# Attention heads gathered into dense rows for the projection, and queries kept a second time by columns

## The edit

Heads of the first four pairs are copied by SyncE's queue from the slots of `oT` into `heads`, 128 rows with one image of every group of two in each half. The projection then takes one 128-row matmul per tile for these four pairs and 64-row ones for the last two; the weights and the place of the bias follow. Queries are emptied a second time, column by column, into `qa` buffers that are free at that time, and the column position terms read them there. In the first chunk ScalarE alone empties the fills of xT; GpSimd's copies of the one-hot rows wait for the first chunk's normed x; the sixth pair's scaling stands in the first score steps of the next chunk instead of between the fills.

```diff
@@ -60,6 +60,7 @@
     return n + n % 2
 
 
+DENSE = 4
 MAX_ROWS = tiles_bound(2, E) * P
 
 
@@ -91,7 +92,7 @@
         self.eid = sb("eid", [1, MAX_ROWS // P], I32)
         self.wqk = sb("wqk", [KC, 2, 2 * C])
         self.wv = sb("wv", [KC, 2, C])
-        self.wo = sb("wo", [P, PAIRS, C])
+        self.wo = sb("wo", [P, 1 + PAIRS - DENSE, C])
         self.qkb = sb("qkb", [P, QKT])
         self.vb = sb("vb", [T, C])
         self.rel8 = sb("rel8", [P, 2, GRID, P])
@@ -281,7 +282,8 @@
     reads |= {4 * DUOS: 3 * DUOS - 1, NF - DUOS: 4 * DUOS - 1}
     EARLY = 3 * DUOS
     FROM = STEPS - EARLY + 2
-    by = [["dve" if n % 2 or c and n < EARLY else "act" for n in range(NF)] for c in range(NCH)]
+    TURNS = 2 * DUOS
+    by = [["dve" if (n % 2 and (c or n >= TURNS)) or c and n < EARLY else "act" for n in range(NF)] for c in range(NCH)]
 
     def emptied_by(e, c, n):
 
@@ -302,7 +304,7 @@
         "sums_stored", "sums_in", "sums_inverted", "inverses_stored", "inverses_in", "heads_scaled"))
     s_onehot, s_ones, s_zero, s_weights = sem("onehots_set"), sem("ones_set"), sem("inverses_zeroed"), sem("keys_scaled")
     s_last, s_tail, s_stats = sem("projected"), sem("residual_added"), sem("stats_taken")
-    s_last_inv = sem("last_sums_inverted")
+    s_last_inv, s_dense = sem("last_sums_inverted"), sem("heads_in_rows")
     s_step, s_var, s_rstd = sem("stats_step"), sem("variance"), sem("rstd")
 
     with ExitStack() as ctx:
@@ -321,6 +323,7 @@
         turned = sb("turned", [4 * GROUP, 2, T])
         pr = sb("pr", [T, PROBS, 2, DUO])
         oT = sb("oT", [P, PAIRS, CT // 2])
+        heads = sb("heads", [P, CT])
         inv = sb("inv", [P, CT // 2])
         sums = sb("sums", [T, 2 * CT // T])
         banks = ctx.enter_context(nc.psum_tensor(f"banks_a{layer}", [P, 8, 512], F32))
@@ -353,6 +356,10 @@
             p, i = divmod(s, CHUNK)
             return p, i, (c * PAIRS + p) % BUFS
 
+        def across(m, g):
+
+            return qa[:, 2 * m].rearrange("p (w i h) -> p i h w", w=GRID, i=CHUNK)[:, 2 * g:2 * g + 2]
+
         def empty(eng, name, c, n):
 
             kind, a, b = fills[n]
@@ -368,7 +375,10 @@
             if kind == "xT":
                 put(xT[:, b, a * DUO:(a + 1) * DUO], src[0:KC, 0:DUO]).then_inc(done, 1)
             elif kind == "qk":
-                put(qk[:, a, b * DUO:(b + 1) * DUO], src[:, 0:DUO], chip.qkb[:, a:a + 1]).then_inc(done, 1)
+                ins = put(qk[:, a, b * DUO:(b + 1) * DUO], src[:, 0:DUO], chip.qkb[:, a:a + 1])
+                if a < 2:
+                    ins = put(across(a, b), src[:, 0:DUO].rearrange("p (i h w) -> p i h w", i=2, h=GRID), chip.qkb[:, a:a + 1])
+                ins.then_inc(done, 1)
             else:
                 at, count = LINES[b]
                 for r in ([a] if kind == "lines" else [0, 1]):
@@ -379,6 +389,19 @@
                     else:
                         ins = put(dst[:, :, :, at:at + count], src[rows, 0:count * CHUNK * GRID].rearrange("p (w i h) -> p i h w", w=count, i=CHUNK))
                 ins.then_inc(done, 1)
+
+        def gather_heads(eng, c, p, parts, done):
+
+            P_ = c * PAIRS + p
+            eng.wait_ge(s_scaled_o, DUOS * (P_ + 1))
+            if c and p == 0:
+                eng.wait_ge(s_side, 3 * CHUNK)
+            to = heads[:].rearrange("p (g o t) -> p o g t", o=2, t=HW)
+            for odd in parts:
+                for hh in range(2):
+                    row = SLOT * odd + OUT_SLOT * hh
+                    at = (2 * p + hh) * HD
+                    eng.dma_start(to[at:at + HD, odd], oT[row:row + HD, p].rearrange("p (g t) -> p g t", t=HW)).then_inc(done, 16)
 
         block = ctx.enter_context(nc.Block())
 
@@ -396,6 +419,14 @@
                     sp.dma_start(qa[row:row + 1, buf, at:at + GROUP * HW],
                                  chip.maxima[g].rearrange("(e r) t -> e (r t)", e=2)[hh:hh + 1]).then_inc(s_row, 16)
                 sp.wait_ge(s_row, 32 * (g + 1))
+                c, k = divmod(g, NG)
+                if k >= 8:
+                    gather_heads(sp, c, (k - 8) // 2, (k % 2,), s_dense)
+                if c and k < 2:
+                    for p in (DENSE - 2, DENSE - 1):
+                        gather_heads(sp, c - 1, p, (k,), s_dense)
+            for p in (DENSE - 2, DENSE - 1):
+                gather_heads(sp, NCH - 1, p, (0, 1), s_dense)
 
         @block.gpsimd
         def _(pool):
@@ -442,6 +473,7 @@
             inverse_deviation(chip, pool, var, s_var, s_rstd)
             if layer == 0:
                 pool.wait_ge(chip.later, chip.all_later)
+            pool.wait_ge(s_xn, DUOS)
             for b in range(BUFS):
                 pool.tensor_copy(ka[:, b].rearrange("p (i k) -> p i k", i=CHUNK),
                                  chip.onehot[:].unsqueeze(1).broadcast_to([P, CHUNK, HW])).then_inc(s_onehot, 1)
@@ -567,14 +599,14 @@
                             scale(c - 1, PAIRS - 2, (n - EARLY) // 2)
                         if c and n == EARLY + 2 * DUOS + 1:
                             invert(c - 1, PAIRS - 1)
-                        if c and n >= slots_01 and (n - slots_01) // 2 < DUOS:
-                            scale(c - 1, PAIRS - 1, (n - slots_01) // 2)
                 if c == 0 and layer == 0:
                     dve.wait_ge(chip.later, chip.all_later)
                 for s in range(AHEAD):
                     row_max(c, s)
                     if s < CHUNK:
                         values(c, s)
+                    if c and s % 2 and s // 2 < DUOS:
+                        scale(c - 1, PAIRS - 1, s // 2)
                 if c:
                     for jj in range(CHUNK):
                         k = side(c, "o", jj)
@@ -649,12 +681,13 @@
                     q = qk[:, int(kind == "both")].rearrange("p (i h w) -> p i h w", i=CHUNK, h=GRID)
                     for g in range(count):
                         to = slice(g * CHUNK * GRID, (g + 1) * CHUNK * GRID)
+                        column = qa[:, 2 * int(kind == "both"), (at + g) * CHUNK * GRID:(at + g + 1) * CHUNK * GRID]
                         if kind == "lines":
-                            rhs = q[:, :, at + g, :] if a == 0 else q[:, :, :, at + g]
+                            rhs = q[:, :, at + g, :] if a == 0 else column
                             ins = pe.matmul(dst[:, to], chip.rel8[:, a, at + g], rhs, start=True, stop=True)
                         else:
                             pe.matmul(dst[0:SLOT, to], chip.rel4[:, 0, at + g], q[:, :, at + g, :], start=True, stop=True)
-                            ins = pe.matmul(dst[SLOT:, to], chip.rel4[:, 1, at + g], q[:, :, :, at + g], start=True, stop=True)
+                            ins = pe.matmul(dst[SLOT:, to], chip.rel4[:, 1, at + g], column, start=True, stop=True)
                 ins.then_inc(s_fill, 1)
 
             def scores(c, s):
@@ -739,14 +772,23 @@
                                         chip.wv[:, kt], start=kt == 0, stop=kt == 1)
                 ins.then_inc(s_side, 1)
 
-            def project(even, odd, g, pairs, done):
-
+            def project_rows(even, odd, g):
+
+                for k, bank in enumerate((even, odd)):
+                    for t in range(2):
+                        at = (2 * g + k) * HW + t * T
+                        pe.matmul(banks[0:T, bank, t * C:(t + 1) * C], heads[:, at:at + T], chip.wo[:, 0],
+                                  start=t == 0, stop=False, skip_group_check=True)
+
+            def project(even, odd, g, done):
+
+                pairs = range(DENSE, PAIRS)
                 for t in range(2):
                     for p in pairs:
                         for k, bank in enumerate((even, odd)):
                             r = SLOT * k
                             ins = pe.matmul(banks[0:T, bank, t * C:(t + 1) * C], oT[r:r + SLOT, p, g * HW + t * T:g * HW + (t + 1) * T],
-                                            chip.wo[r:r + SLOT, p], start=p == 0 and t == 0, stop=p == PAIRS - 1 and t == 1, skip_group_check=True)
+                                            chip.wo[r:r + SLOT, 1 + p - DENSE], start=False, stop=p == PAIRS - 1 and t == 1, skip_group_check=True)
                             if t == 1 and p == pairs[-1]:
                                 ins.then_inc(done, 1)
 
@@ -760,9 +802,16 @@
                     if s == 0 and c:
                         pe.wait_ge(s_scaled_o, c * PAIRS * DUOS)
                         pe.wait_ge(s_neg, c * NG + 2)
-                        for g in range(DUOS):
-                            pe.wait_ge(s_side_out, side(c, "o", max(0, 2 * g - 2)))
-                            project(out_bank(2 * g), out_bank(2 * g + 1), g, range(PAIRS), s_side)
+                        pe.wait_ge(s_dense, 64 * DENSE * c)
+                        pe.wait_ge(s_side_out, side(c, "o", 0))
+                        project_rows(out_bank(0), out_bank(1), 0)
+                        project_rows(out_bank(2), out_bank(3), 1)
```

(17 more changed lines are left out.)

## What the kernel has to compute

```python
qkv = x.reshape(B, HW, C) @ qkv_w + qkv_b          # HW = 196, C = 192
q, k, v = ...                                      # 12 heads of 16
attn = einsum('bqd,bkd->bqk', q * scale, k)
rel_h = einsum('bhwc,hkc->bhwk', r_q, Rh)
rel_w = einsum('bhwc,wkc->bhwk', r_q, Rw)
attn = attn + rel_h[..., :, None] + rel_w[..., None, :]
out = softmax(attn) @ v
x = x + (heads of out side by side) @ proj_w + proj_b
```

## Baseline

| what | value |
|---|---|
| median of 3 runs | 2412.1 us (2390.64 to 2414.44) |
| profiled execution, its own time | 2395.0 us |
| its span | 2393.2 us |
| mean granted TensorE clock | 0.909 |
| TensorE matmuls busy | 2047.1 us (86%) |
| VectorE busy | 1053.8 us (44%) |
| ScalarE busy | 790.3 us (33%) |
| GpSimd busy | 715.3 us (30%) |

### One profiled run, no edit

One profiled execution on the slowest core, in us unless ns is written; L12 is line 12 of the kernel. 1 busy time (PEld: TensorE's weight loads), 2 busy tenths in 40 slices (PEclk: granted clock), 3 DMA queues, 4 the chain that ended last, 5 costly groups with the idle time before them and its releaser, 6 DMA issues. The chain is left out here.

```text
span 2393.2 us, 48146 instructions
## 1 busy us (share of the span) xinstructions
PE 2047.1 (86%) x17661; PEld 1737.5 (73%) x17662; DVE 1053.8 (44%) x2434; ACT 790.3 (33%) x1414; POOL 715.3 (30%) x1020
## 2 busy tenths in 40 slices
PE   6999985997696988999985999983999986699993
PEld 4777773996475986767763899972776865599993
DVE  4654545222554334645556222216564546522223
ACT  1341432443112321440431444434252241133334
POOL 3242323342101003232432344432243141334442
PEclk9999995999796998999985999995999996699997
DMA  4222207112004002212325211112323125111114
GB/s 125 47 46 46 47 20 219 32 39 63 19 0 150 18 3 41 36 32 46 55 61 176 89 39 39 38 43 70 50 49 54 22 46 172 55 40 39 39 39 135
DMA packets 64312, 142.38 MB, mean 59 GB/s; under 512 B 23957, under 2 KB 48393, under 8 KB 62888
## 3 DMA queue, kind: packets, MB, share of 16 engines
q0 software_dynamic: 36448, 75.22, 13.9%
q1 hardware_dynamic: 27720, 65.17, 9.0%
HBM read 83.92 MB, written 25.07 MB: 46 GB/s over the span
## 5 line engine op out<-in xcount | busy, mean ns | idle before, releaser
L1303 PE MATMUL pH_f<-xT_f,own_f 96*128 96x128 f32 (+3 forms) x3840 | 489.1, 284 | 2.2 <-DVE xT_f L1380 2.2
L1303 PEld LDWEIGHTS pH_f<-xT_f,own_f 96*128 96x128 f32 (+1 forms) x3840 | 472.9, 194 | 3.8 <-DVE xT_f L1380 3.8
L521 DVE TENSOR_REDUCE nm_a<-banks_a 98x2 f32<-98x392 f32 x576 | 298.7, 560 | 171.2 <-PE banks_a L670 171.0
L1313 PE MATMUL pY_f<-w,hT_f 128*128 (+1 forms) x2112 | 370.5, 326 | 3.3 <-DVE y_f L1392 2.3
L1313 PEld LDWEIGHTS pY_f<-w,hT_f 128*128 128x128 f32 (+1 forms) x2112 | 340.4, 186 | 4.5 <-issue 4.5
L466 ACT ACTIVATE pr_a<-banks_a 98x784 f32<-98x784 f32 x288 | 235.5, 819 | 278.9 <-PE banks_a L713 178.0
L1352 ACT ACTIVATE hT_f<-pH_f 128x384 f32<-128x384 f32 (+1 forms) x336 | 165.3, 492 | 477.1 <-PE pH_f L1303 477.1
L1269 POOL DMA_INDIRECT expert_rows_out<-y_f,dst x144 | 142.2, 987 | 432.0 <-DVE y_f L1392 423.2
L670 PE MATMUL banks_a<-ka_a,qa_a 48*98 48x196 f32 x2304 | 253.0, 337 | 13.3 <-DVE nm_a L521 12.2
L697 PE MATMUL banks_a<-qa_a,ka_a 49*98 49x196 f32 x2304 | 228.5, 333 | 5.2 <-ACT pr_a L466 3.9
L670 PEld LDWEIGHTS banks_a<-ka_a,qa_a 48*98 48x98 f32 x2304 | 178.1, 161 | 66.1 <-DVE nm_a L521 50.3
(11 more groups left out here) (213 smaller groups left out, 2306.3 us busy)
## 6 DMA issues: line engine op xcount, KB each, us to landing
w<-in_L_w_dram SPq DMA_DIRECT2D x6, 4608.0 KB
qa_a<-bias_a POOLq DMA_DIRECT2D x144, 98.0 KB
got_f<-expert_rows_out SPq DMA_DIRECT2D x40, 294.0 KB
qa_a<-qk_a POOLq DMA_DIRECT2D x72, 98.0 KB
ka_a<-qk_a POOLq DMA_DIRECT2D x72, 98.0 KB
expert_rows_in<-xn POOLq DMA_DIRECT2D x12, 588.0 KB, 29.4
inv_a<-inverses POOLq DMA_DIRECT2D x132, 52.1 KB, 2.1
rel<-in_L_rel_dram SPq DMA_DIRECT2D x3, 1792.0 KB
```

The lines of the kernel that those rows point to most:

```text
L521: dve.tensor_reduce(nm[:, g % 2, hh, j], banks[0:T, score_bank(u, hh), 0:DUO].rearrange("p (t k) -> p t k", t=2), AX.X, ALU.max, negate=Tr ...
L1303: ins = pe.matmul(pH[:, k % 2, g, j * rows:(j + 1) * rows], own[0:kk, k % 2, kt, f:f + P], xT[0:kk, k % 2, kt], start=kt == 0, stop=kt == 1)
L1313: ins = pe.matmul(pY[:, t * C:(t + 1) * C], hT[:, k % 2, j, t * r:(t + 1) * r], w2[:, bass.ds(e * (KF * C) + j * C, C)], start=j == 0, sto ...
```

## On the chip

Change in run time: +1.2%.

The changed kernel takes 2431.4 us (2427.79 to 2445.31, 4 runs) against 2413.11 us before. The medians lie 18.3 us apart; the ratio of the two sets of runs is 1.0121 with a 95% interval of 1.0075 to 1.0168: slower by about 1.2%, where 2360 us, some 2% faster, was forecast. The profiled execution is the longest of the four, 2445.31 us, so what its trace shows is a little worse than the median.

The account below looks back on a forecast made before the run. TensorE was taken as the limit where the change acts; 8 - 1 + 6.5 + 1.6 + 2 = 17 us a layer, 51 for three layers, gave 2360 us, range 2338 to 2392.

Parts of the forecast that it names:

- Fills: Position lines and mixed fills of each attention layer: contiguous query columns save 2.2 us per chunk plus 1, 6.5 us a layer.
- the moved scaling: Between the fills: the sixth pair's scaling no longer delays an emptied bank, saving 1.6 us of idle TensorE a layer.
- Second copies of the queries: In the fills: the added copies of the queries hide under matmuls, so no cost was counted.
- Middle projection: Projection in mid-layer: a new 6 us wait for gathered heads eats the 5.2 us gain of dense matmuls, 1 us worse.
- End of the layer: Last projection: 5.2 us shorter, and dense work of two groups fills TensorE's 3.3 us idle hole (2.6); about 8 us gained.
- Start of the layer: Start of chunk one, with xT emptied by ScalarE alone: an allowance of 2 us gained a layer.
- The level: Whole kernel: from a starting level between the median and the profiled run, 51 us less gives about 2360 us.
- The rival at 2430 us: Middle projections and steps behind at half clock for 15 us or more after the 6 us wait, fills delayed; chance 0.04.

## Review

### Why the prediction was wrong

The prediction added up what each stage would save and took every us saved in the fills as a us of the end. That step failed. The fills did become shorter, but the operands for the stage behind them did not come sooner.

The main cause of the slowdown: the queries by columns, with the moved scaling, let TensorE finish the fills before GpSimd's queue had scattered the first pair's operands. A wait of up to 4.6 us arose that the kernel before did not have, and in four chunks of six the granted clock fell to half for the whole stage behind it. From the first scores to the end of that stage the changed kernel took 39.0 us (203.84 to 242.86), the one before 20.9 (208.33 to 229.23); the other three such chunks lost 18.0 to 18.6 us as well. With TensorE kept busy over that wait alone, the changed kernel took 2371.0 instead of 2431.4 us; with only a late scatter added, the old one took 2543.8 instead of 2411.1 us; with the columns alone undone, the changed one took 2383.1 us.

The Trainium skill says in "TensorE: Matmul & The Clock Gate", section "HAM oscillation — how this bites in real kernels", that a wait for a transfer between groups of matmuls can throttle the array so that the next group starts cold. The traces agree: behind the waits of 1.23 us and more the score records went from 0.91 to 1.63 us per eight.

Point by point:

- **Fills, forecast to save 6.5 us a layer, and 1.6 us more by the moved scaling.** Right in size. From the keys' fills (180.82 before, 177.69 after) to the end of the last mixed fill (208.40 and 200.51) it took 27.6 and 22.8 us: 4.8 us in this second chunk, 5.5 and 5.9 in those of the other layers, against 3.3 + 1.6 forecast; a first chunk saved 2.3, 2.4 and 1.7 us against 3.3. Missed was what the gain runs into. GpSimd's queue, the kernel before first, then the changed one (in each the first and the eighth transfer of the first pair's scatter):

```profile
198.12 0.51 POOL L420 DMA_DIRECT2D qa_a<-qk_a  x1
201.50 0.49 POOL L420 DMA_DIRECT2D ka_a<-qk_a  x1
208.33 0.91 PE L670 MATMUL banks_a<-ka_a,qa_a 48*98 48x196 f32 x8
```
```profile
194.93 0.51 POOL L451 DMA_DIRECT2D qa_a<-qk_a  x1
198.31 0.49 POOL L451 DMA_DIRECT2D ka_a<-qk_a  x1
```

  The eight transfers end their issue at 198.8 in the changed kernel and have landed at 203.8, 5.0 us later. In the kernel before the eighth was issued by 202.0; with the same 5.0 us, which is an estimate, it landed near 207.0, and the scores began at 208.3. Only 1.3 us of slack were there to be won. Counted from the keys' fills, the scatter starts after 17.3 us before and 17.2 us after: in both kernels it stands in GpSimd's queue right behind the transfers of the inverses, and nothing in the change brings it forward. In this chunk it has landed some 26.2 us after the start of the keys' fills, while the fills end after 27.6 us before, 22.8 in the changed kernel, and 25.7 with the columns undone. So the moved scaling, which stayed in that last kernel, had used up the slack already (its wait was 0.60 us), and the columns won nothing here but the longer wait.
- **Second copies of the queries, forecast to hide under matmuls.** Nearly: they write at a stride and take 0.87 us on VectorE and 0.91 on ScalarE, against 0.62 and 0.59 of the first copies; TensorE waits for them 0.2 to 0.9 us at a time.
- **Middle projection, forecast 1 us worse: a new wait of 6 us for the gathered heads against 5.2 us of shorter work.** The wait was 5.6 to 6.2 us, and 6.2 to 7.1 with the gather alone. Its parts were off: four issues took 2.5 us and not 1. The dense records took 0.18 us, not 0.16, and the half-row ones 0.09, not 0.08: with the clock kept up, the whole middle projection lasted 12.0 us against 15.8, a gain of 3.8 and not 5.2. In the changed kernel it started at half clock behind the wait and lasted 14.7, 14.4 and 13.9 us, a gain of 1.1 to 1.9. So the gather and dense projection without anything else took 2409.2 us against 2404.2: no gain that can be measured, with the end's gain spent on the middle and on a half clock after it.
- **End of the layer, forecast 8 us faster.** Right in sum, in part by luck. From the first scaled pair's matmul to the next sublayer's first transpose the old kernel took 26.3 us (340.0 to 366.3), the new one 17.9 (376.4 to 394.3); the three layers gained 8.4, 5.7 and 8.8 us. In the first and third layer the old projection itself began at half clock behind a wait of 3.31 and 3.23 us (32 records in 5.4 us in the first) and took 18.6 and 18.4 us; in the second, behind 1.63 us, it stayed at full clock and took 15.8. Filling the idle time with dense work saved these 2.6 to 2.8 us too, which the forecast did not have, while the work itself shrank by less than the 5.2 us that it had.
- **Start of the layer, forecast 2 us faster.** Right for the first layer (the first query fill at 26.6 instead of 28.7), too small for the others: see the last section.
- **The level, about 2360 us.** 51 us less than a level between 2412.1 and 2395.0 is 2344 to 2361, so 2360 was the upper end of that. This is small against the miss.
- **The rival at 2430 us.** It named a fall of the clock and its time was right, but that was luck: it tied the fall to the wait for the heads, and keeping TensorE busy at the other wait, with the wait for the heads left as it was, brought 60 us. What the wait for the heads does is smaller. The projection behind it starts at half clock and the clock is back before it ends. In one layer of the changed kernel a fall comes later, from 268 to 302 us, worth some 17 us (121.5 us from the end of the middle projection to the next sublayer before, 130.8 after, though the end gained 8.4). The clock had read 1.00 for ten us ahead of it, and the last waits were 0.42, 0.21 and 0.67 us, which the old kernel has at the same place without a fall. Such a late fall stands in 4 of the 12 middle stages traced with the wait for the heads, in none of the 3 of the old kernel and in none of the 3 with that wait filled; that the wait causes it is likely, not shown. The rival was given 4 chances in 100 for want of asking what each shortened stretch feeds.

An account of the profiled pair, worked out from these figures: four falls (72.7 us), 14.0 us of waits for the scatter, 17.7 for the heads and 17 for the later fall make +121; the three ends (22.9), the starts (1.7, 8.5 and 8.6 from the first normed tile to the first query fill), the fills (22.6 in all) and the middle projections (4.4) make -69. The difference, +52, is near the +50.3 of the two spans.

### What to carry to other kernels

Before a stage is made faster, ask what else must be there when it ends: a stage that ends before its rival chain (here a scatter with 1.3 us of slack) gives back nothing but a wait. Here waits of 1.2 to 4.6 us on TensorE were each followed by a loss of some 18 us, 4 to 15 times their length, because the half clock held for the whole next stage. To see it, compare record counts in windows of equal length, not busy times; to test it, fill the wait with matmuls of no use, or add the bare wait to the old kernel.

### What the runs showed of the hardware

- A short wait was enough for the clock to fall here. In the changed kernel waits of 0.77 and 0.82 us between the fills and the scores left it at 1.00, and 1.23 us was followed by 0.50. The length is not all: at the end of the second attention layer of the kernel before, a wait of 1.63 us ahead of the projection left it at 1.00.
- A busy engine did not bring it back. At the half clock TensorE was busy for 15.00 of 15 us with scores (48 x 98 by 196) and values (96 x 98 by 192), and stayed at 0.50 for 37 us and more. In the kernel before, the same stage, started at full clock, stayed there. Behind the next wait, of 6.16 us, 16 dense records of 128 rows took 5.41 us at 0.50, and the half-row ones right behind them ran at 0.96 and then 1.00. What made the difference was not tried.
- Reading the moving operand at a stride of 56 bytes made a matmul slower. In the fills of the position terms a record (128 x 128 by 112) took about 0.17 us at a stride and 0.13 contiguous. In the mixed fills a pair of records, one in each half of the columns, started every 0.19 us with one of them strided and every 0.095 us contiguous. The Trainium skill, "SBUF — State Buffer", section "Door 1: The DMA port swizzle (why `[64,N]` ≈ `[32,N]`)", states 16-byte lines, with a penalty for each access that crosses to a new one; the direction agrees here.
- VectorE's normings were slower with GpSimd's copies of the one-hot rows beside them. In the second attention layer 16 normings took 11.51 us in the kernel before and 4.73 us with the copies put behind them. Every traced kernel with the copies put off has about 4.7 us there, and the two where they are not put off, the gather alone and the old kernel with the late scatter, have 11.51. The delay was not tried by itself, and in the trace of before some normings are slow ahead of the first copy (GpSimd's records start at 901.39; its times are rough), so that the copies are the cause is likely, not shown. With ScalarE's emptying it was worth some 8.5 us a layer in the last two, from the first normed tile to the first query fill. The timeline of VectorE, before and then after:

```profile
896.74 11.51 DVE L510 TENSOR_SCALAR xn_a<-res,mean,rstd 98x192 f32<-98x192 f32 x16 [1.24 <-POOL rstd L255]
```
```profile
920.90 4.73 DVE L542 TENSOR_SCALAR xn_a<-res,mean,rstd 98x192 f32<-98x192 f32 x16 [1.24 <-POOL rstd L256]
```
